# Two attentions and two feed-forward layers: the second attention's order of work in a fixed pattern

## The chip, the cores and the metric

The kernel runs on one core of a Trainium2 chip. A core has TensorE (matrix products, into PSUM), VectorE, ScalarE, GpSimd (called POOL in the rows) and SyncE, which here issues DMAs. Each engine runs its own list of instructions in the order in which the kernel wrote it, and the engines wait for each other by semaphores. The metric is the time of one execution on the device, in microseconds; smaller is better. The runs of the kernel before took 551.40, 551.45 and 552.19 us.

## The reference, cut to what matters

x has 16 batches of 128 rows and 256 columns, the context 16 of 128 by 192. Four blocks follow, each added to x: a one-head cross attention, a feed-forward layer with 64 slots and a GRU, a cross attention with 16 heads and its own feed-forward layer, and a mixture of 8 experts of which each row takes 2. The change is in the third, and in the normalisation and routing that prepare the fourth:

```python
q = (x @ Wq + bq).reshape(B, N, NUM_HEADS, HEAD_DIM)          # 16 heads of 16
k = (y @ Wk + bk).reshape(B, M, NUM_HEADS, HEAD_DIM)
scores = jnp.einsum('bnhd,bmhd->bhnm', q, k) * scale
attn = jax.nn.softmax(scores, axis=-1)
out = jnp.einsum('bhnm,bmhd->bnhd', attn, v).reshape(B, N, IMAGE_DIM)
h = jax.nn.relu(out @ W1 + b1)                                # 512 wide
x = x + h @ W2 + b2
...
scores = softmax(layernorm(x) @ gate_w.T)                     # fourth block: 2 of 8 experts a row
```

## The kernel before, in words

The batches come in four groups (g) of four. The first two blocks and the keys, queries and values of the third are worked group by group, up to about 185 us. Then the second attention runs by units: unit u = 2b + t is half of the heads (t) of batch b, so there are 32 units. For each unit TensorE does a score phase (score1: eight heads at a time against a key matrix spread over the heads), a turn of the eight probability matrices (turn_probs1), and an attend phase (attend1). For each batch it does a hidden phase (hidden1, 256 to 512) and an outputs phase (outputs1, 512 to 256). The same phase names stand in other engines' lists for their share:

- VectorE: shift(u) takes the row maximum of the scores (and for odd units below 16 also subtracts it), divide(b) normalises the attended heads and transposes them, add_outputs(b) adds the feed-forward result to x and takes statistics. gather_stats, norm_x4 and the route_ and early_ steps prepare the experts: row norm, the choice of experts, and the ranks from which the first nine tiles of rows are gathered.
- ScalarE: exp1(u) is the exponential, in eight instructions of one head each with the maximum as bias, or in one instruction where VectorE has subtracted; probs1_turned(u) copies the turned probabilities from PSUM to SBUF; hidden1(b) is the relu, four instructions.
- GpSimd: spread_keys(u) makes the key matrix of a unit, root(g) the inverse root of the variances.

The buffers set some waits. The turned probabilities have one place, banks 4 and 5 of PSUM: turn_probs1(u) waits for the copy of unit u-1, and attend1(u) for the copy of its own unit. Hidden and outputs share bank 7 (FEED), so hidden1(b) waits until VectorE has added the outputs of batch b-1. The scores have two places, by t.

The order of the calls is written out by hand for each engine, about 120 lines for TensorE in the second attention. In the old lists a score stands between other phases nearly everywhere, and the copies of ScalarE stand in changing places between the exponentials.

Of the kernel before, what the change touches and what calls it, by code (L numbers as in the profile page):

```python
# [33 lines left out]
COUNT_AT = 13  # L34
# [34 lines left out]
def build(nc, x_d, ctx_d, ctxT_d, keep_d, fold_d, rows_d, w13_d, w2_d, xh_d, early_d, out_d):  # L69
    with ExitStack() as stack:  # L70
# [229 lines left out]
        ON_ACT = ((0, 1), (1, 0), (1, 1))  # L300
# [68 lines left out]
        def _(pool):  # L369
# [97 lines left out]
            spread_keys(13)  # L467
            spread_keys(14)
            root(0, "xh4")
            spread_keys(15)  # L470
            spread_keys(16)
# [7 lines left out]
            spread_keys(22)  # L479
            spread_keys(23)  # L480
# [5 lines left out]
            spread_keys(29)  # L486
            spread_keys(30)
            root(2, "xh4")
            spread_keys(31)
            fetch(0)  # L490
# [31 lines left out]
        def _(act):  # L522
# [246 lines left out]
            probs1_turned(2)  # L769
            probs1_turned(3)  # L770
            exp1(4)
            hidden1(0)
            probs1_turned(4)
            exp1(5)
            exp1(6)
            probs1_turned(5)
            hidden1(1)
            exp1(7)
            probs1_turned(6)
            exp1(8)  # L780
            probs1_turned(7)
            probs1_turned(8)
            exp1(9)
            hidden1(2)
            probs1_turned(9)
            exp1(10)
            probs1_turned(10)
            exp1(11)
            hidden1(3)
            probs1_turned(11)  # L790
            exp1(12)
            probs1_turned(12)
            exp1(13)
            hidden1(4)
            exp1(14)
            probs1_turned(13)
            hidden1(5)
            rows4_turned(0)
            exp1(15)
            probs1_turned(14)  # L800
            exp1(16)
            probs1_turned(15)
            hidden1(6)
            probs1_turned(16)
            exp1(17)
            exp1(18)
            probs1_turned(17)
            hidden1(7)
            exp1(19)
            probs1_turned(18)  # L810
            exp1(20)
            probs1_turned(19)
# [4 lines left out]
            exp1(22)  # L817
            hidden1(9)
            rows4_turned(1)
            exp1(23)  # L820
            probs1_turned(22)
            exp_gate(0, EB)
            probs1_turned(23)
            exp1(24)
            hidden1(10)
            probs1_turned(24)
            exp1(25)
            exp1(26)
            probs1_turned(25)
            hidden1(11)  # L830
            exp1(27)
            probs1_turned(26)
            hidden1(12)
            exp1(28)
            probs1_turned(27)
# [3 lines left out]
            hot_columns(1, 0)  # L839
            hidden1(13)  # L840
            exp1(30)
            rows4_turned(2)
            probs1_turned(30)
            exp1(31)
            hidden1(14)
            probs1_turned(31)
# [47 lines left out]
        def _(pe):  # L894
# [491 lines left out]
            score1(6)  # L1386
            outputs1(0)
            turn_probs1(5)
            score1(7)
            hidden1(1)  # L1390
            turn_probs1(6)
            score1(8)
            attend1(4)
            attend1(5)
            outputs1(1)
            turn_probs1(7)
            score1(9)
            attend1(6)
            attend1(7)
            turn_probs1(8)  # L1400
            hidden1(2)
            score1(10)
            turn_probs1(9)
            outputs1(2)
            score1(11)
            attend1(8)
            attend1(9)
            turn_probs1(10)
            hidden1(3)
            score1(12)  # L1410
            turn_probs1(11)
            outputs1(3)
            score1(13)
            attend1(10)
            attend1(11)
            turn_probs1(12)
            hidden1(4)
            score1(14)
            turn_probs1(13)
            outputs1(4)  # L1420
            score1(15)
            attend1(12)
            hidden1(5)
            attend1(13)
            turn_x4(0)
            outputs1(5)
            turn_probs1(14)
            score1(16)
            gate_logits(0)
            attend1(14)  # L1430
            turn_probs1(15)
            hidden1(6)
            score1(17)
            turn_probs1(16)
            score1(18)
            attend1(15)
            outputs1(6)
            turn_probs1(17)
            score1(19)
            hidden1(7)  # L1440
            turn_probs1(18)
            attend1(16)
            attend1(17)
            score1(20)
            outputs1(7)
            turn_probs1(19)
            score1(21)
            hidden1(8)
            attend1(18)
            attend1(19)  # L1450
            turn_probs1(20)
            outputs1(8)
            score1(22)
            turn_probs1(21)
            hidden1(9)
# [3 lines left out]
            turn_x4(1)  # L1459
            outputs1(9)  # L1460
            turn_probs1(22)
            gate_logits(1)
            score1(24)
            turn_probs1(23)
            hidden1(10)
            score1(25)
            attend1(22)
            attend1(23)
            turn_probs1(24)
            score1(26)  # L1470
            outputs1(10)
            attend1(24)
            turn_probs1(25)
            hidden1(11)
            score1(27)
            attend1(25)
            outputs1(11)
            turn_probs1(26)
            score1(28)
            hidden1(12)  # L1480
            turn_probs1(27)
            score1(29)
            outputs1(12)
            attend1(26)
            attend1(27)
            count(0)
            turn_probs1(28)
            score1(30)
            turn_probs1(29)
            hidden1(13)  # L1490
            attend1(28)
            attend1(29)
            score1(31)
            turn_x4(2)
            outputs1(13)
            turn_probs1(30)
            gate_logits(2)
            attend1(30)
            hidden1(14)
            turn_probs1(31)  # L1500
            place_early()
            attend1(31)
            outputs1(14)
            hidden1(15)
# [56 lines left out]
        def _(dve):  # L1561
# [42 lines left out]
            def norm_x4(g):  # L1604
                norm(g, X[g], XH4[g], D, "xh4")
# [802 lines left out]
```

## Time and profile before

| what | value |
|---|---|
| runs | 551.40, 551.45, 552.19 us |
| profiled execution | 552.13 us, span on the core 550.3 us |
| mean granted clock of TensorE | 0.999 |
| TensorE busy | 537.7 us, 98% |
| VectorE busy | 283.3 us, 51% |
| ScalarE busy | 253.8 us, 46% |
| GpSimd busy | 168.5 us, 31% |
| chain that ended last | TensorE 95%, ScalarE 2%, VectorE 1% |

The span is the time between the first and the last instruction on the core; the execution's own time has a little around it. A busy share is a mean over stages with different limits, and a busy TensorE isn't one at its peak, because the ends of its matrix products are modelled; the distances between starts are the safer measure. In the timelines a product of two fp32 matrices stands as two records, so the 8 products of a hidden phase are x16.

### The profile page before, as it was taken

How to read it: one execution, taken by the hardware profiler on the slowest of the kernel's cores; microseconds unless marked ns; L12 is line 12 of the kernel's file. 1: busy time of each engine (PE TensorE's matmuls, PEld its weight loads, DVE VectorE, ACT ScalarE, POOL GpSimd, SP SyncE). 2: the span in 40 equal slices, each digit the busy share in tenths (PEclk: the TensorE clock that was granted, in tenths of full speed). 3: DMA queues.
4: the chain of work that ended last, by engine and by line, in shares of the span. 5: the costliest groups of instructions: out<-in, count | busy, mean ns of one | idle time of the engine just before them, and what ended most of it. 6: DMA issues, size and time to landing. Idle time of an engine off the chain costs nothing.

```text
span 550.3 us, 11061 instructions
## 1 busy us (share of the span) xinstructions
PE 537.7 (98%) x3967; PEld 443.9 (81%) x3968; DVE 283.3 (51%) x847; ACT 253.8 (46%) x587; POOL 168.5 (31%) x152
## 2 busy tenths in 40 slices
PE   9999999999999999999999889999999999999995
PEld 7887868777555676767777679999999999999995
DVE  4867676988462776855788865722212121212110
ACT  1344476263346767687787834542121212222221
POOL 2211000002154222332222043344335535454533
PEclk9999999999999999999999999999999999999999
DMA  8940000000110000300470656978688878777733
GB/s 321 403 141 1 2 0 2 0 2 1 38 39 0 2 2 1 116 1 2 150 272 7 229 201 226 303 209 259 211 251 226 258 222 250 228 244 235 241 65 38
DMA packets 28651, 74.30 MB, mean 135 GB/s; under 512 B 5600, under 2 KB 20320, under 8 KB 23360
## 3 DMA queue, kind: packets, MB, share of 16 engines
q1 hardware_dynamic: 18592, 61.87, 31.6%
q0 software_dynamic: 7488, 10.39, 9.8%
q10 hardware_dynamic: 2528, 1.48, 0.9%
q8 instruction: 25, 0.41, 0.3%
q14 instruction: 18, 0.15, 0.1%
HBM read 62.88 MB, written 10.85 MB: 134 GB/s over the span
## 4 chain that ended last, share of the span: by engine, by line
PE 95%; ACT 2%; DVE 1%; issue 1%; POOL 0%; DVEq 0%; POOLq 0%
PE ps L897 65%; PE ps L1193 12%; PE ps L901 11%; PE ps L1041 1%; PE ps L1050 1%; PE ps L1053 1%; ACT ring L617 1%; PE ps L1044 1%; PE ps L981 1%; PE ps L1024 1%; ACT ring L624 1%; ACT ring L658 0%; POOL out_x L422 0%; ACT HF L629 0%; PE ps L1122 0%
## 5 line engine op out<-in xcount | busy, mean ns | idle before, releaser
L897 PE MATMUL ps<-keep,arena 128*128 128x128 f32 (+2 forms) x976 | 114.9, 274 | 0.0
L897 PEld LDWEIGHTS ps<-keep,arena 128*128 128x128 f32 x976 | 112.8, 192 | 1.5 <-issue 1.1
L2014 DVE TENSOR_TENSOR keep<-keep,ps 128x512 f32<-128x512 f32 x39 | 26.8, 687 | 148.0 <-PE ps L897 140.0
L422 POOL DMA_INDIRECT out_x<-arena,row_no x38 | 59.9, 1576 | 102.7 <-DVE row_w L2009 51.5
L1193 PE MATMUL ps<-arena,keep 128*128 x312 | 73.7, 380 | 0.1
L665 ACT COPY keep<-ps 128x256 f32<-128x256 f32 x39 | 14.5, 372 | 105.5 <-PE ps L901 105.5
L381 POOL TENSOR_TENSOR ring<-arena,keep 128x512 f32<-128x512 f32 x32 | 33.4, 1047 | 97.0 <-PE ps L897 79.8
L1193 PEld LDWEIGHTS ps<-arena,keep 128*128 128x128 f32 x312 | 56.4, 190 | 6.6 <-issue 0.3
L617 ACT ACTIVATE ring<-ps,mx 128x128 f32<-128x128 f32 x192 | 52.1, 403 | 6.3 <-DVE mx L1714 6.3
L897 PE MATMUL ps<-ring,arena 128*32 128x128 f32 (+1 forms) x640 | 53.1, 348 | 1.5 <-ACT ring L624 1.4
L373 POOL TENSOR_TENSOR var_x<-var_x,minus_half 128x4 f32<-128x4 f32 x16 | 16.5, 1035 | 115.1 <-DVE var_x L1570 115.1
L897 PE MATMUL ps<-arena,keep 128*128 128x256 f32 (+1 forms) x144 | 44.2, 454 | 0.5 <-ACT arena L571 0.5
L624 ACT COPY ring<-ps 128x1024 f32<-128x1024 f32 x32 | 33.2, 1039 | 16.4 <-PE ps L901 15.9
L669 ACT ACTIVATE keep<-ps 128x512 f32<-128x512 f32 x39 | 23.3, 596 | 35.7 <-PE ps L897 35.6
L1714 DVE TENSOR_REDUCE mx<-ps 128x8 f32<-128x1024 f32 x24 | 29.2, 1216 | 17.9 <-PE ps L897 17.7
L901 PEld LDWEIGHTS ps<-keep,ring 128*128 128x128 f32 x256 | 28.2, 141 | 11.8 <-issue 8.4
L897 PE MATMUL ps<-keep,w_first 128*128 128x128 f32 x320 | 37.7, 275 | 0.0
L897 PEld LDWEIGHTS ps<-keep,w_first 128*128 128x128 f32 x320 | 36.7, 192 | 0.1
L897 PEld LDWEIGHTS ps<-ring,arena 128*32 128x32 f32 (+1 forms) x640 | 22.6, 124 | 17.3 <-issue 14.3
L897 PEld LDWEIGHTS ps<-arena,keep 128*128 128x128 f32 x144 | 26.4, 190 | 12.4 <-issue 9.5
L901 PE MATMUL ps<-keep,ring 128*128 128x128 f32 x256 | 34.2, 277 | 1.4 <-ACT arena L634 1.1
L897 PEld LDWEIGHTS ps<-OT,keep 128*128 128x128 f32 x256 | 29.8, 192 | 4.7 <-issue 3.6
(266 smaller groups left out, 815.1 us busy)
## 6 DMA issues: line engine op xcount, KB each, us to landing
arena<-in_w SPq DMA_DIRECT2D x29, 1024.0 KB, 5.0
w_first<-in_w SPq DMA_DIRECT2D x10, 1024.0 KB, 5.0
arena<-in_w SPq DMA_DIRECT2D x8, 512.0 KB, 7.5
keep<-in_keep SPq DMA_DIRECT2D x1, 3115.0 KB, 20.8
ring<-in_fold SPq DMA_DIRECT2D x1, 2112.0 KB, 12.8
arena<-in_x SPq DMA_DIRECT2D x4, 512.0 KB, 10.6
arena<-in_ctxT SPq DMA_DIRECT2D x4, 512.0 KB, 7.6
arena<-in_ctx SPq DMA_DIRECT2D x4, 384.0 KB, 11.2
```

The costliest lines, as they stand in the source:

```text
L373: pool.tensor_tensor(v[:, :], v[:, :], minus_half[:, :], ALU.pow).then_inc(s["rs_" + name], 1)
L381: pool.tensor_tensor(KB[u % 2], KT[g][:, t, bb * S:(bb + 1) * S].unsqueeze(1).broadcast_to([P, HT4, S]), kept("head_mask").unsqueeze(2).br ...
L422: pool.indirect_dma_start(out=out_d, out_offset=bass.IndirectOffsetOnAxis(ap=rows_at, axis=0), in_=YO[t % DEEP], in_offset=None, compute_o ...
L617: ins = act.activation(PP[u % 2][:, h, :], scores_of(u)[:, h, :], ACT.Exp, bias=mx[u % 2][:, h:h + 1], scale=1.0)
L624: act.copy(PQ[u % 2], ps[:, 4:6, :].rearrange("p t (h n) -> p (t h) n", h=4)).then_inc(s["pt"], 1)
L665: act.copy(XIT[r % 2], XT_PS.rearrange("p (k n) -> p k n", k=KD)).then_inc(xt, 1)
L669: act.activation(HA[r % 2], ps[:, 2 * (r % 2), :], ACT.Silu).then_inc(silu, 1)
L897: ins = pe.matmul(out, w, m, start=(k == 0), stop=(k == len(pairs) - 1))
L901: return pe.transpose(out, t, ident)
L1193: ins = pe.matmul(Y_PS[r % 2], HA[r % 2][:, k * P:(k + 1) * P], w2e[:, bass.ds(at + k * D, D)], start=(k == 0), stop=(k == INTER // P - 1))
L1714: dve.tensor_reduce(mx[u % 2][:, :], scores_of(u), AXX, ALU.max, negate=True).then_inc(s["neg"], 1)
L2014: dve.tensor_tensor(HA[r % 2], HA[r % 2], ps[:, 2 * (r % 2) + 1, :], ALU.mult).then_inc(act_ok, 1)
```

## The change

It has three parts.

1. The order of the second attention is made regular. TensorE does, for every batch, both scores, then both attends of the batch before, hidden of batch b-2, the turn of the even unit, outputs of batch b-2, the turn of the odd unit. ScalarE does the even exponential, the relu of b-2, the odd exponential, then both copies. VectorE does both maxima, divide, add_outputs, with the routing steps between. Around the gate logits of a group the order on ScalarE is both exponentials, a copy, the relu, a copy.
2. norm_x4 of the first three groups moves from VectorE to GpSimd, four instructions each.
3. The one-hot columns of the early ranks move to GpSimd, sixteen instructions. Before, VectorE made the eight of the first choice in one instruction and ScalarE the eight of the second in eight instructions and a pass over all. The count of the early ranks waits for one batch less (COUNT_AT).

```diff
-COUNT_AT = 13
+COUNT_AT = 12
...
-        ON_ACT = ((0, 1), (1, 0), (1, 1))
+        ON_ACT = ((1, 0), (1, 1))
...
+            def norm_x4(g):
+                pool.wait_ge(s["rs_xh4"], g + 1)
+                for t in range(GB):
+                    ins = pool.tensor_scalar(XH4[g][:, t, 0:D], X[g][:, t, 0:D], mv["x", g][:, t, 0:1], var["x", g][:, t:t + 1],
+                                             ALU.subtract, ALU.mult)
+                ins.then_inc(s["xh4"], 1)
+
+            def early_columns(k):
+                pool.wait_ge(cols_known, 1)
+                for b in range(EB):
+                    ins = pool.tensor_scalar(hot_early[k][:, b, :], kept("col_no"), col_early[:, k * EB + b:k * EB + b + 1], None, ALU.is_equal)
+                ins.then_inc(columns_ok[k], 1)
...
+            norm_x4(0)
             spread_keys(16)
...
             spread_keys(31)
+            early_columns(0)
+            early_columns(1)
             fetch(0)
...
-            early_columns(0)
...
-            hot_columns(1, 0)
...
+            hidden1(11)
             exp1(27)
             probs1_turned(26)
+            probs1_turned(27)
+            exp1(28)
             hidden1(12)
```

Three places of the built programs follow; the rows name line, operation, what is written from what, and the shape. ps is PSUM, ring the buffers of probabilities and keys, OT the attended heads, HF the hidden layer, mx the row maxima.

ScalarE before, from the relu of batch 10 to the relu of batch 12 (HF is written by the relu, rows with mx are exponentials, COPY to ring are the turned probabilities; here the copy of unit 24, exponentials 25 and 26, copy 25, the relu, exponential 27, copy 26):

```order
L629 ACTIVATE HF0<-ps,ab1_col 128x128 x4
L624 COPY ring<-ps 128x1024
L617 ACTIVATE ring<-ps,mx1 128x128 x8
L617 ACTIVATE ring<-ps,mx0 128x128 x8
L624 COPY ring<-ps 128x1024
L629 ACTIVATE HF1<-ps,ab1_col 128x128 x4
L617 ACTIVATE ring<-ps,mx1 128x128 x8
L624 COPY ring<-ps 128x1024
L629 ACTIVATE HF0<-ps,ab1_col 128x128 x4
```

ScalarE after, the same stretch (copy 25, exponential 26, the relu, exponential 27, copies 26 and 27, exponential 28):

```order
L647 ACTIVATE HF0<-ps,ab1_col 128x128 x4
L642 COPY ring<-ps 128x1024
L635 ACTIVATE ring<-ps,mx0 128x128 x8
L647 ACTIVATE HF1<-ps,ab1_col 128x128 x4
L635 ACTIVATE ring<-ps,mx1 128x128 x8
L642 COPY ring<-ps 128x1024 x2
L635 ACTIVATE ring<-ps,mx0 128x128 x8
L647 ACTIVATE HF0<-ps,ab1_col 128x128 x4
```

Before, the copies of units 25 and 26 stand apart, each behind one exponential. Now the relu of batch 11 stands between the exponentials of batch 13, and both copies of batch 13 stand together behind its odd exponential.

TensorE before, from the outputs phase of batch 10 (HF0) to the hidden phase of batch 12 (OT0). Rows with 128x512 are scores (x2 is one), 32x128 attends (x8 is one), keep,ring turns, OT hidden, HF outputs:

```order
L897 MATMUL ps<-keep,HF0 128x256 x4
L897 MATMUL ps<-ring,arena 32x128 x8
L901 MATMUL ps<-keep,ring 128x128 x8
L897 MATMUL ps<-OT1,keep 128x128 x8
L897 MATMUL ps<-ring,arena 128x512 x2
L897 MATMUL ps<-ring,arena 32x128 x8
L897 MATMUL ps<-keep,HF1 128x256 x4
L901 MATMUL ps<-keep,ring 128x128 x8
L897 MATMUL ps<-ring,arena 128x512 x2
L897 MATMUL ps<-OT0,keep 128x128 x8
```

TensorE after, from the hidden phase of batch 10 to the hidden phase of batch 11 and the turn behind it:

```order
L914 MATMUL ps<-OT0,keep 128x128 x8
L918 MATMUL ps<-keep,ring 128x128 x8
L914 MATMUL ps<-keep,HF0 128x256 x4
L914 MATMUL ps<-ring,arena 128x512 x4
L914 MATMUL ps<-ring,arena 32x128 x16
L914 MATMUL ps<-OT1,keep 128x128 x8
L918 MATMUL ps<-keep,ring 128x128 x8
L914 MATMUL ps<-keep,HF1 128x256 x4
L918 MATMUL ps<-keep,ring 128x128 x8
```

The two scores stand together (x4), then both attends (x16), and hidden, turn, outputs and turn follow without another phase between.

ScalarE before, at the start of the second attention (the exponential of unit 2, the copy of unit 1, and on to the copy of unit 4):

```order
L617 ACTIVATE ring<-ps,mx0 128x128 x8
L624 COPY ring<-ps 128x1024
L605 COPY arena<-ps 128x64x16
L611 ACTIVATE ring<-ring 128x1024
L624 COPY ring<-ps 128x1024 x2
L617 ACTIVATE ring<-ps,mx0 128x128 x8
L629 ACTIVATE HF0<-ps,ab1_col 128x128 x4
L624 COPY ring<-ps 128x1024
```

ScalarE after, the same place:

```order
L635 ACTIVATE ring<-ps,mx0 128x128 x8
L642 COPY ring<-ps 128x1024
L623 COPY arena<-ps 128x64x16
L629 ACTIVATE ring<-ring 128x1024
L642 COPY ring<-ps 128x1024
L635 ACTIVATE ring<-ps,mx0 128x128 x8
L642 COPY ring<-ps 128x1024
L629 ACTIVATE ring<-ring 128x1024
L647 ACTIVATE HF0<-ps,ab1_col 128x128 x4
L642 COPY ring<-ps 128x1024 x2
```

The copy of unit 3 was the second of the pair (x2) and now stands behind the exponential of unit 4; the exponential of unit 5 stands ahead of the relu of batch 0.

## Rows read from the trace of the kernel before

**Rows 1.** The windows, 300 to 320 us; columns: engines' busy us, granted clock, DMA.
```profile
300.00:320.00 20.00, 16.60 (x184) 12.72 (x180) 15.53 (x51) 14.20 (x38) 1.60 (x2) 1.00 0.45 160
```

**Rows 2.** TensorE's timeline, one batch; columns: start, us, line, tiles, count, idle before.
```profile
201.41 2.14 PE L897 MATMUL ps<-ring,arena 64*128 64x512 f32 x36
203.49 1.09 PE L901 MATMUL ps<-keep,ring 128*128 128x128 f32 x8
204.41 1.95 PE L897 MATMUL ps<-OT,keep 128*128 128x128 f32 x16
206.29 1.13 PE L897 MATMUL ps<-ring,arena 64*128 64x512 f32 x4
207.35 1.09 PE L901 MATMUL ps<-keep,ring 128*128 128x128 f32 x8
208.28 1.90 PE L897 MATMUL ps<-keep,HF 128*128 128x256 f32 x8
210.11 2.14 PE L897 MATMUL ps<-ring,arena 64*128 64x512 f32 x36
```

**Rows 3.** The timeline of all engines, start of the second attention.
```profile
180.09 1.06 ACT L611 ACTIVATE ring<-ring 128x1024 f32<-128x1024 f32 x1
...
181.05 1.01 ACT L624 COPY ring<-ps 128x1024 f32<-128x1024 f32 x1
...
185.46 1.86 PEld L897 LDWEIGHTS ps<-OT,keep 128*128 128x128 f32 x16 [0.20 <-issue]
...
185.52 2.17 ACT L617 ACTIVATE ring<-ps,mx 128x128 f32<-128x128 f32 x8 [1.01 <-DVE mx L1714]
...
188.76 1.13 PE L897 MATMUL ps<-ring,arena 64*128 64x512 f32 x4
...
191.20 2.17 ACT L617 ACTIVATE ring<-ps,mx 128x128 f32<-128x128 f32 x8 [0.36 <-DVE mx L1714]
```

**Rows 4.** ScalarE's timeline, end of the second attention.
```profile
294.41 2.19 ACT L617 ACTIVATE ring<-ps,mx 128x128 f32<-128x128 f32 x8
296.41 1.10 ACT L624 COPY ring<-ps 128x1024 f32<-128x1024 f32 x1
...
306.23 1.12 ACT L629 ACTIVATE HF<-ps,ab_col 128x128 f32<-128x128 f32 x4
...
315.29 1.14 ACT L629 ACTIVATE HF<-ps,ab_col 128x128 f32<-128x128 f32 x4 [0.61 <-PE ps L897]
316.30 1.03 ACT L624 COPY ring<-ps 128x1024 f32<-128x1024 f32 x1
```

**Rows 5.** TensorE's timeline, end of the second attention.
```profile
299.42 1.13 PE L897 MATMUL ps<-ring,arena 64*128 64x512 f32 x4
...
307.40 2.00 PE L897 MATMUL ps<-keep,HF 128*128 128x256 f32 x8 [0.77 <-ACT HF L629]
...
313.20 2.05 PE L897 MATMUL ps<-OT,keep 128*128 128x128 f32 x16
...
317.38 0.65 PE L897 MATMUL ps<-ring,arena 128*32 128x128 f32 x16 [0.87 <-ACT ring L624]
317.95 2.00 PE L897 MATMUL ps<-keep,HF 128*128 128x256 f32 x8
320.63 2.02 PE L897 MATMUL ps<-OT,keep 128*128 128x128 f32 x16 [0.67 <-DVE arena L1738]
322.49 0.38 PE L901 MATMUL ps<-keep 128*128 128x128 f32 x2
323.42 0.41 PE L901 MATMUL ps<-keep 128*128 128x128 f32 x2 [0.55 <-ACT keep L665]
```

**Rows 6.** Groups of instructions, GpSimd of the whole span and VectorE 180 to 320.
```profile
L381 POOL TENSOR_TENSOR ring<-arena,keep 128x512 f32<-128x512 f32 x32 | 33.4, 1047 | 97.0 <-PE ps L897 79.8 <-ACT arena L600 17.2
...
L373 POOL TENSOR_TENSOR var_x<-var_x,minus_half 128x4 f32<-128x4 f32 x16 | 16.5, 1035 | 115.1 <-DVE var_x L1570 115.1
...
L1806 DVE SCALAR_TENSOR_TENSOR routing<-routing 128x64 f32<-128x64 f32 x1 | 0.2, 220 | 0.0
```

More of the change, by code:

```diff
@@ L779, in _ @@
             probs1_turned(6)
+            probs1_turned(7)
             exp1(8)
-            probs1_turned(7)
+            hidden1(2)
+            exp1(9)
             probs1_turned(8)
-            exp1(9)
-            hidden1(2)
             probs1_turned(9)
             exp1(10)
+            hidden1(3)
+            exp1(11)
             probs1_turned(10)
-            exp1(11)
-            hidden1(3)
             probs1_turned(11)
             exp1(12)
+            hidden1(4)
+            exp1(13)
             probs1_turned(12)
-            exp1(13)
-            hidden1(4)
+            probs1_turned(13)
             exp1(14)
-            probs1_turned(13)
+            rows4_turned(0)
             hidden1(5)
-            rows4_turned(0)
             exp1(15)
             probs1_turned(14)
+            probs1_turned(15)
             exp1(16)
-            probs1_turned(15)
+            exp1(17)
+            probs1_turned(16)
             hidden1(6)
-            probs1_turned(16)
-            exp1(17)
+            probs1_turned(17)
             exp1(18)
-            probs1_turned(17)
             hidden1(7)
@@ L1399, in _ @@
             attend1(7)
+            hidden1(2)
             turn_probs1(8)
-            hidden1(2)
+            outputs1(2)
+            turn_probs1(9)
             score1(10)
-            turn_probs1(9)
-            outputs1(2)
             score1(11)
@@ L1407, in _ @@
             attend1(9)
+            hidden1(3)
             turn_probs1(10)
-            hidden1(3)
+            outputs1(3)
+            turn_probs1(11)
             score1(12)
-            turn_probs1(11)
-            outputs1(3)
             score1(13)
@@ L1459, in _ @@
             turn_x4(1)
+            hidden1(9)
+            turn_probs1(22)
             outputs1(9)
-            turn_probs1(22)
-            gate_logits(1)
+            turn_probs1(23)
             score1(24)
-            turn_probs1(23)
-            hidden1(10)
             score1(25)
@@ L1468, in _ @@
             attend1(23)
+            gate_logits(1)
             turn_probs1(24)
+            hidden1(10)
+            turn_probs1(25)
+            outputs1(10)
             score1(26)
-            outputs1(10)
+            score1(27)
             attend1(24)
-            turn_probs1(25)
+            attend1(25)
             hidden1(11)
-            score1(27)
-            attend1(25)
+            turn_probs1(26)
             outputs1(11)
-            turn_probs1(26)
+            turn_probs1(27)
             score1(28)
-            hidden1(12)
-            turn_probs1(27)
             score1(29)
-            outputs1(12)
             attend1(26)
@@ L1486, in _ @@
             count(0)
+            hidden1(12)
             turn_probs1(28)
+            outputs1(12)
+            turn_probs1(29)
             score1(30)
-            turn_probs1(29)
-            hidden1(13)
+            score1(31)
             attend1(28)
             attend1(29)
-            score1(31)
             turn_x4(2)
+            hidden1(13)
+            turn_probs1(30)
             outputs1(13)
[L1496 to L1499, printed above, removed]
             turn_probs1(31)
             place_early()
+            gate_logits(2)
+            hidden1(14)
+            attend1(30)
             attend1(31)
```

130 lines of the change are left out of this document (61 added, 69 removed).

## The prediction

> **What bounds the kernel now.** I read three views, in this order. The windows give, for each stretch, the busy time of every engine: in 300 to 320 us TensorE is busy 16.60 of 20 us at a granted clock of 1.00, and ScalarE 14.20 [rows 1]. So before the change TensorE sets the pace nearly everywhere, with a few us of waiting at the end of the second attention. The timeline of TensorE then shows one batch of the second attention: from the score phase at 201.41 to the one at 210.11 it runs without a gap, 8.70 us, and the phases can be priced from the distances of their starts [rows 2]. The timelines of all engines and of ScalarE show how soon one engine follows another; these distances are the terms below [rows 3 to 5].
>
> I use letters for the phases: S score, A attend, H hidden, T turn of the probabilities, O outputs on TensorE; E exponentials, C the copy of the turned probabilities, F the feed-forward step (relu of the hidden layer) on ScalarE. Prices: S 1.06 (206.29 to 207.35), S with a pair of A 2.07 (201.41 to 203.49, so the pair is 1.01), T 0.93, H 1.88, O 1.83 [rows 2]. From the start of S to the start of its E, with VectorE's row maximum between, 2.44 (188.76 to 191.20) [rows 3]. From H to F 2.09 (313.20 to 315.29), from F to the next ScalarE step 1.01 (315.29 to 316.30), from an eight-part E to the next step 2.00 (294.41 to 296.41), from F to the O that waits for it 1.17 (306.23 to 307.40), from C to the TensorE phase that waits for it 1.08 (316.30 to 317.38) [rows 4, 5]. An odd-numbered unit below 16 has E in one piece, 0.96 to the next step (180.09 to 181.05) [rows 3].
>
> **What decides after the change.** TensorE runs S S A A H T O T for each batch. ScalarE runs E(even), F, E(odd), C(even), C(odd). The turned probabilities have one place in PSUM, so the second T of a batch waits for C(even), and in the new order C(even) stands behind E(odd), which stands behind F, which waits for H. The next S is queued behind that T on TensorE. This closes a ring: T 0.93, S 1.06, S with A A 2.07, H to F 2.09, F 1.01, E(odd) 2.00, C to T 1.08. The sum is 10.24 us a batch where E(odd) is in eight parts, and 9.20 where it is in one piece. E(even) isn't in the ring: it is ready 2.44 + 2.00 = 4.44 after S, F can start only 1.06 + 2.07 + 2.09 = 5.22 after S. TensorE alone would need at most its old 8.70. Between the S at 188.76 and the one at 299.42, twelve batches later, the kernel before took 110.66 us, 9.22 a batch with its three extra jobs [rows 3, 5]. So the new ring is slower than the pace of before from unit 16 on, and about as slow below it, where the old pace is 8.70.
>
> That ScalarE's order costs TensorE time is already in the trace: at 307.40 O waits 0.77 us for an F that stands on ScalarE behind one-hot columns [rows 4, 5]. The Trainium skill says the same in Perfetto Trace Analysis, section Tensor Engine Instruction: ScalarE, VectorE and GpSimd execute strictly first in, first out, and TensorE alone may pull weight loads ahead. The trace agrees by that 0.77; the sum doesn't need the sentence.
>
> **The sum**, from H of batch 0 to the end of H of batch 15; before: 185.46 to 322.49, which is 137.03 us [rows 3, 5].
> - Start. ScalarE now has E(4) ahead of C(3), which the second attend of batch 1 waits for. E(4) starts at 185.52 because it waits for VectorE; C(3) can start at 187.52, that attend at 188.60, and H(0) half a pair later at 189.10: 3.64 late [rows 3].
> - H(0) to S(6): H to F 2.09, F to O 1.17, O 1.83, T 0.93: 6.02.
> - S(6) to S(14), four rings of 9.20: 36.80.
> - S(14) to S(16), with the turn of the first group of rows (eight transposes like T, less about 0.1 since H then follows the same tile shape): 9.20 + 0.85 = 10.05.
> - S(16) to S(18) and S(24) to S(26), where gate logits follow and the order on ScalarE is E E C F C: E(odd) ends its turn 2.44 + 2.00 + 2.00 = 6.44 after S; T(even) starts at about 4.7, H at 5.6, F at 7.6, O at 8.8, the next S at 10.6: 21.20 for both.
> - Three plain rings of 10.24: 30.72. One with the turn of the second group: 11.09.
> - S(28) to S(30): H(12) waits until VectorE has read the counts. Two maxima end about 3.6 after S(28), and six small router steps of 0.22 (with gaps between them) follow [rows 6]; H could start at 3.4, so I take 1.7 of 0 to 2.5: 11.94.
> - S(30) to T(31): 10.24 - 0.93 + 0.85 = 10.16. Then T(31), the early places and gate logits with VectorE's answers, 2.45 (an estimate between T alone, 0.93, and 4); H to F to O 3.26; O to H(15) 2.68 (317.95 to 320.63); H(15) 1.86 (to 322.49) [rows 5]: 10.25.
> The total is 151.86, so the end of the attention moves by +14.8 us.
>
> What lies behind it moves along whole: after 322.49 the trace of before has TensorE waiting for 0.55 once (at 323.42 [rows 5]) and then busy without a break to the end of the expert tiles; no more than that can be given back. Against the profiled execution (552.13 us, span 550.3) the sum is 566.9, against the median of the runs, 551.45, it is 566.3. I take 566.5.
>
> **What costs nothing.** VectorE loses three norms and a pass over eight one-hot columns, ScalarE nine passes over the other eight; neither engine's loss shortens the ring, and the waits near the end of the attention (0.77, 0.87 and 0.67 [rows 5]) are inside the 137.03. GpSimd gains 12 norm pieces of 256 columns and 16 one-hot columns of 128. No row shows either. The nearest are its 128x512 product of 1.05 us and its power of four columns of 1.04 [rows 6]; by columns a one-hot would be 0.3, by the other row 1.05. A norm of four pieces is at most 4.2 us, in a batch of 10 us in which GpSimd has two products; the sixteen one-hots are 5 to 17 us, with about 15 us from the known columns (about 8 after S(28)) to the place where TensorE wants them (23 after S(28)). So 0, with 2 us as the far end; I take 0, as the products' row is the nearer kind of work.
>
> **The rivals.**
> 1. TensorE decides and the change is faster. The pattern has three changes of tile shape a batch (64-row scores, 32-column attends, full-array rest) where the old one had five, and a change shows as 0.20 us in which the weight loads wait [rows 3]. Two fewer in twelve batches is 4.8 us; the waiting of 3.4 us in 300 to 320 and 0.67 behind it goes too [rows 1, 5]: 551.45 - 8.9 = 542.6. It decides if ScalarE's ring is under 8.6 us. It speaks against it that three long ScalarE steps (F, E, C: 4.09 us) must fit between the end of H and the second T, where TensorE has T and O, 2.76. The rule by which this rival goes is in TensorEngine Tiling (Array Packing), section Key Properties: a change of tiling mode drains TensorE. The trace's 0.20 agrees with it.
> 2. GpSimd's pieces are the bound: at 1.3 us for a one-hot (its power row and the columns added) the sixteen take 21 us, 6 beyond the 15: 572.5.
> 3. TensorE's clock falls in the new waits. In 300 to 320 it waited 3.4 us in all and kept 1.00 [rows 1]; the single wait at the start is now 3.6 us long. At the lower of its two levels, 1.2 GHz instead of 2.4, the TensorE part of a batch takes 8.7 us more: 575.
> 4. A smaller loss, because the experts' weights or routing set the start of the tiles and only part of the delay arrives. But TensorE's one wait behind the attention was 0.55 us, for a ScalarE copy; at most that is saved: the time would be 566. Only if my ring is too long does the loss shrink; at 9.6 instead of 10.24 in the later batches it is 5 us less, 561.5.
>
> **How the numbers follow.** The forecast gets 0.80; the faster case 0.05; GpSimd 0.06; the clock 0.03; the smaller loss 0.06, of which a third would come out close to no change. The range of the likeliest case is 563 to 571: 0.2 us on each of twelve rings down, the same up with the 2 us of GpSimd. The 8-in-10 range reaches toward the cases on both sides, to 562 and 573. With 0.2% (1.1 us) as what a measurement of this kernel can tell from no change, faster is 0.05, the same 0.02, slower 0.93.
>
> **What would show it.** In the timeline of TensorE: a wait of about 3.6 us near 185, ended by a ScalarE copy; then in every batch a short wait of O for F, and from unit 19 on a wait of about 1.2 us of the second T, ended by a ScalarE copy; a distance of 9.2 and then 10.2 us from one pair of scores to the next. ScalarE should be nearly full from H's end to the second C and idle after it. It is wrong if the pairs of scores stand 8.6 us apart, if the waits of TensorE name GpSimd's columns or norms, or if the granted clock is under 1.00 in the attention.

## The result, and the profile after

The changed kernel takes 571.3 us, the median of nine runs from 568.18 to 573.25; the kernel before took 551.95 us beside it (ten runs, 551.22 to 552.63). The ratio is 1.0343, with a 95% interval of 1.0318 to 1.0367. The forecast was 566.5 us in a range of 562 to 573. The direction, the ring and its place came out; 4.8 us did not, and they are the lesson of this case.

First the page of the profile: busy time, share of the span and instructions of each engine, and the granted clock of TensorE in 40 slices of 14.3 us.

```profile
PE 542.0 (95%) x3967; PEld 449.0 (79%) x3968; DVE 280.2 (49%) x834; ACT 251.6 (44%) x578; POOL 192.1 (34%) x180
PEclk9999999999999799999999899999999999999999
```

TensorE was 98% busy before and is 95% busy now, in a span that is 20 us longer. The second row has two slices under 9, the 14th (a 7) and the 23rd (an 8): they begin at 185 and 314 us, and the clock fell in both. Next the waits of TensorE in the whole span: who was waited for, us in total, how often, the longest.

```profile
PE ps L918 <- ACT ring L642: 6.6, 8, 1.1
PE ps L914 <- ACT HF L647: 3.7, 11, 0.4
PE ps L914 <- ACT ring L642: 3.5, 1, 3.5
PE ps L918 <- ACT ring L635: 2.5, 2, 1.2
PE ps L914 <- DVE routing L1841: 1.8, 1, 1.8
...
PE ps L914 <- DVE gl L2034: 0.9, 1, 0.9
...
PE ps L1167 <- DVE hot_tile_early L1899: 0.5, 1, 0.5
```

L918 is a turn, L642 ScalarE's copy of the turned probabilities, L635 its exponentials, L647 its relu. Eight turns wait for the copy C, at most 1.1 us each, eleven O wait for F, and one attend waits 3.5 us for C(3). The lines left out are one wait of 1.3 us at the start of the program and three of at most 0.6. GpSimd's new work (L393, L400) stands nowhere.

TensorE's timeline (start, us, line, tiles, count, idle time before and what ended it), at the start of the pattern, from A(3) and H(0) to S(6):

```profile
188.98 1.08 PE L914 MATMUL ps<-ring,arena 128*32 128x128 f32 x16 [3.55 <-ACT ring L642]
189.99 3.79 PE L914 MATMUL ps<-OT,keep 128*128 128x128 f32 x16
...
197.82 3.00 PE L914 MATMUL ps<-ring,arena 64*128 64x512 f32 x40
```

The same view at its end, from S(26) and H(11) past S(28), H(12), T(31) and H(14) to the end of H(15):

```profile
297.50 3.00 PE L914 MATMUL ps<-ring,arena 64*128 64x512 f32 x40
300.42 2.05 PE L914 MATMUL ps<-OT,keep 128*128 128x128 f32 x16
...
303.71 2.00 PE L914 MATMUL ps<-keep,HF 128*128 128x256 f32 x8 [0.36 <-ACT HF L647]
306.77 1.06 PE L918 MATMUL ps<-keep,ring 128*128 128x128 f32 x8 [1.06 <-ACT ring L642]
307.77 3.00 PE L914 MATMUL ps<-ring,arena 64*128 64x512 f32 x40
...
312.88 2.90 PE L914 MATMUL ps<-OT,keep 128*128 128x128 f32 x16 [1.79 <-DVE routing L1841]
...
331.17 1.06 PE L918 MATMUL ps<-keep,ring 128*128 128x128 f32 x8 [1.06 <-ACT ring L642]
332.71 0.56 PE L1167 MATMUL ps<-hot_tile_early,ring 128*128 128x18 bf16 x16 [0.48 <-DVE hot_tile_early L1899]
...
334.72 2.02 PE L914 MATMUL ps<-OT,keep 128*128 128x128 f32 x16 [0.88 <-DVE gl L2034]
...
342.44 0.38 PE L918 MATMUL ps<-keep 128*128 128x128 f32 x2
```

Where before one batch ran without a gap in 8.70 us [rows 2], the second turn now waits 1.06 us behind O (306.77). ScalarE says why, in the same batch:

```profile
299.93 2.18 ACT L635 ACTIVATE ring<-ps,mx 128x128 f32<-128x128 f32 x8 [3.35 <-DVE mx L1731]
302.51 1.14 ACT L647 ACTIVATE HF<-ps,ab_col 128x128 f32<-128x128 f32 x4 [0.40 <-PE ps L914]
303.53 2.20 ACT L635 ACTIVATE ring<-ps,mx 128x128 f32<-128x128 f32 x8
305.53 1.09 ACT L642 COPY ring<-ps 128x1024 f32<-128x1024 f32 x1
```

From F to the end of C(even) ScalarE has no gap, and before F it waits 0.40 us for H: F, E(odd) and C(even) stand in one row between H and the second turn. The end of H(15), at 322.49 before [rows 5], is now at 342.44. What lies behind it takes 228 us in both kernels, so all 20 us arise in the attention. The windows show the clock there (us, busy us of each engine, granted clock in the third column from the right):

```profile
188.00:190.00 2.00, 1.02 (x17) 0.61 (x17) 0.24 (x1) 1.89 (x3) 0.00 (x0) 0.50 0.00 0
190.00:192.00 2.00, 2.00 (x13) 2.00 (x10) 1.63 (x4) 0.00 (x0) 0.00 (x0) 0.50 0.00 0
...
314.00:316.00 2.00, 2.00 (x12) 2.00 (x11) 1.68 (x5) 0.19 (x1) 2.00 (x3) 0.50 0.26 17
```

0.50 is the lower of the two levels, 1.2 GHz. At the start it was reached while TensorE waited; behind the wait of H(12) it was reached only when H(12) was already running, as 312 to 314 still has 0.95. H(0), 1.88 us at the full clock, takes 3.58 here, and H(12) 2.68.

### The profile page after: what moved, and what is told of

Same layout as the page of the kernel before. It is cut to its first block, busy times and chain, and to the rows that moved or that the text cites. A ratio compares the mean times of both kernels' runs of the same rounds, so it can differ in the third digit from the quotient of the medians.

```text
span 570.4 us, 11066 instructions
## 1 busy us (share of the span) xinstructions
PE 542.0 (95%) x3967; PEld 449.0 (79%) x3968; DVE 280.2 (49%) x834; ACT 251.6 (44%) x578; POOL 192.1 (34%) x180
## 4 chain that ended last, share of the span: by engine, by line
PE 87%; ACT 7%; DVE 3%; issue 2%; DVEq 1%; POOL 0%; POOLq 0%
PE ps L914 61%; PE ps L1210 12%; PE ps L918 9%; ACT ring L635 4%; ACT HF L647 1%; PE ps L1058 1%; ACT ring L642 1%; PE ps L1067 1%; DVE mx L1731 1%; PE ps L1070 1%; PE ps L1061 1%; PE ps L998 1%; PE ps L1041 1%; POOL out_x L435 0%; DVE heads_out L1745 0%
## 5 line engine op out<-in xcount | busy, mean ns | idle before, releaser
L635 ACT ACTIVATE ring<-ps,mx 128x128 f32<-128x128 f32 x192 | 52.2, 398 | 24.6 <-DVE mx L1731 24.6
L1210 PEld LDWEIGHTS ps<-arena,keep 128*128 128x128 f32 x312 | 56.4, 190 | 6.7 <-issue 0.6
L914 PE MATMUL ps<-ring,arena 128*32 128x128 f32 (+1 forms) x640 | 49.3, 347 | 3.7 <-ACT ring L642 3.5
L914 PEld LDWEIGHTS ps<-ring,arena 128*32 128x32 f32 (+1 forms) x640 | 24.1, 126 | 25.2 <-issue 12.9
L918 PE MATMUL ps<-keep,ring 128*128 128x128 f32 x256 | 35.1, 282 | 9.1 <-ACT ring L642 6.6
L918 PEld LDWEIGHTS ps<-keep,ring 128*128 128x128 f32 x256 | 29.4, 145 | 16.2 <-issue 13.1
L642 ACT COPY ring<-ps 128x1024 f32<-128x1024 f32 x32 | 33.3, 1042 | 15.8 <-PE ps L918 15.6
L914 PE MATMUL ps<-OT,keep 128*128 128x128 f32 x256 | 34.8, 293 | 3.3 <-DVE routing L1841 1.8
L914 PEld LDWEIGHTS ps<-OT,keep 128*128 128x128 f32 x256 | 32.2, 204 | 5.7 <-issue 4.7
```

The lines of the kernel that those rows point to most:

```text
L635: ins = act.activation(PP[u % 2][:, h, :], scores_of(u)[:, h, :], ACT.Exp, bias=mx[u % 2][:, h:h + 1], scale=1.0)
L642: act.copy(PQ[u % 2], ps[:, 4:6, :].rearrange("p t (h n) -> p (t h) n", h=4)).then_inc(s["pt"], 1)
L914: ins = pe.matmul(out, w, m, start=(k == 0), stop=(k == len(pairs) - 1))
L918: return pe.transpose(out, t, ident)
L1210: ins = pe.matmul(Y_PS[r % 2], HA[r % 2][:, k * P:(k + 1) * P], w2e[:, bass.ds(at + k * D, D)], start=(k == 0), stop=(k == INTER // P - 1))
```

## The experiments

Letters are those of the prediction. "C(3) first" below is the third kernel, which serves as the base of several others because it runs steadily.

**Which part of the change costs: the places.** The kernel before with GpSimd's part alone; VectorE's three norms and the columns on VectorE and ScalarE go.

```diff
 spread_keys(15)
+norm_x4(0)
...
+norm_x4(1)
...
+norm_x4(2)
...
+early_columns(0)
+early_columns(1)
 fetch(0)
```

> The kernel before with only GpSimd's part of the change: the first three groups' norms and all sixteen early one-hot columns on GpSimd, every order on TensorE, ScalarE and VectorE as before. If GpSimd's new work costs nothing on the path (my theory): 550.5 to 552, the ratio to the kernel before 0.997 to 1.001, since the wait of 0.77 us of O(13) for F(13) goes and no new wait takes its place. If GpSimd's pieces are what TensorE waits for (rival): 554 or more, with a wait of the turn of a group of rows or of the early places that GpSimd ends.

Measured: 550.15 us, ratio 0.9965 (0.9948 to 0.9983). TensorE's waits in the attention no longer contain the one for F(13) [rows 5], and no wait names GpSimd. The longest that is left:

```profile
PE ps L914 <- ACT ring L642: 1.2, 2, 0.8
```

GpSimd's part is a small gain, 0.35 us more than the expected range. The wait for F(13) has gone, and so has one of 1.05 us that a turn had for a ScalarE copy in the kernel before:

```profile
310.46 1.06 PE L901 MATMUL ps<-keep,ring 128*128 128x128 f32 x8 [1.05 <-ACT arena L634]
```

The profiled execution of this kernel took 554.49 us and the other six 549.23 to 550.50, so only the attention is read from its trace.

**Which part: the order.** The kernel after with the norms and columns on VectorE (its list here), and out of GpSimd's.

```diff
 add_outputs(4)
+norm_x4(0)
...
 add_outputs(8)
+norm_x4(1)
...
 early_ranks()
+norm_x4(2)
 add_outputs(12)
+early_columns(0)
+early_columns(1)
```

> The kernel after with GpSimd's part undone: the three norms and the sixteen early one-hot columns on VectorE, the new orders kept. If the new order alone makes the loss (my theory): 569 to 573, a ratio of 1.031 to 1.039 to the kernel before, the same rings of 9.15 and 10.27 us. If GpSimd's pieces make part of it (rival): lower than the kernel after by more than 2 us, 569 or less.

Measured: 572.5 us, ratio 1.0362 (1.0340 to 1.0384), the same as after. The order makes the whole loss, and the rival that GpSimd bounds the kernel falls.

**The start.** One line of ScalarE's list.

```diff
-exp1(4)
 probs1_turned(3)
+exp1(4)
 exp1(5)
 hidden1(0)
```

> The kernel after with one line moved: on ScalarE the copy C(3) stands ahead of E(4) again. Theory: the wait of 3.6 us at the start of the fixed pattern goes, and with it the first fall of the clock: H(0) starts near 185.5 instead of 190.0, and S(6) near 193.4 instead of 197.8, so 4.5 us less: 566.8, and the granted clock shows one fall (near 310) instead of two. Rival, that the end of the attention is set by something late in it (routing, the counts): less than 1 us changes. Rival, that the clock falls whatever the start does: H(0) early by 3.6 us only, the fall still there, 568.

Measured: 566.18 us, ratio 1.0263 (1.0249 to 1.0277), five runs within 0.9 us of each other. TensorE's timeline, from H(0) to S(6), and H(12) later:

```profile
185.78 2.05 PE L914 MATMUL ps<-OT,keep 128*128 128x128 f32 x16
...
193.20 3.00 PE L914 MATMUL ps<-ring,arena 64*128 64x512 f32 x40
...
308.18 2.02 PE L914 MATMUL ps<-OT,keep 128*128 128x128 f32 x16 [1.79 <-DVE routing L1841]
```

S(6) is 4.6 us earlier, as the theory had it. But both falls of the clock are gone, not one: H(12) waits 1.79 us as in the kernel after, and runs at the full clock. So that wait can have a fall behind it and need not.

**The clock.** Products of zeros fill TensorE's two longest waits, so that only the clock changes.

```diff
+def fill(n, b):
+    for _ in range(n): mm(bank(b)[:, 0:D], [(blank[:, 0:P], blank[:, 0:D])])
 attend1(2)
+fill(14, FEED)
 attend1(3)
...
 count(0)
+fill(7, 4)
 hidden1(12)
```

> The kernel after with products of zeros on TensorE in its two longest waits: 14 of 128x256 ahead of A(3) and 7 ahead of H(12); their results are not used, the order and all waits stay. Theory: the two falls of the granted clock follow these two waits, so they go: from H(0) to S(6) 6.0 instead of 7.8 us, from S(28) to S(30) 12.0 instead of 13.3, 3.1 us less, 568.2, and less spread between the runs. Rival, that the clock falls for a cause outside these waits: 571 as after, the two falls still there. Rival, that the products themselves get in the way: over 572.

Measured: 571.46 us, ratio 1.0362 (1.0348 to 1.0376), runs within 0.6 us. No gain, yet the clock stayed at 1.00 throughout, and S(6) followed H(0) after 6.09 us. The products were too many: the 14 took 6.25 us, so that H(0) started at 192.04 instead of 189.99. What the clock gave, they took. Hence a second kernel with fill(7, FEED) and fill(3, 4):

> The kernel after with half as many products of zeros in the two waits, 7 ahead of A(3) and 3 ahead of H(12), since one of them took 0.446 us, not 0.236, so that 14 and 7 were longer than the waits themselves. Theory: the clock stays at 1.00, H(0) starts at 190.0 and H(12) 5.1 us after S(28) as in the kernel after, S(6) follows H(0) after 6.1 instead of 7.8 us and S(30) follows H(12) after 7.25 instead of 8.2: 2.7 us less than the kernel after, 568.6, with the runs within 1 us of each other. Rival, the time that the clock takes is hidden later: 571.3.

Measured: 569.5 us, ratio 1.0306 (1.0265 to 1.0347), runs from 568.41 to 570.14. The intervals of the ratios of this kernel and of the kernel after overlap, so the times alone don't settle it; the traces and the spans do. The window of the first stretch (columns as above), and then TensorE's timeline, where blank marks the products:

```profile
190.00:192.00 2.00, 2.00 (x20) 2.00 (x20) 1.59 (x4) 0.30 (x2) 0.00 (x0) 1.00 0.00 0
```

The timeline:

```profile
185.42 3.29 PE L914 MATMUL ps<-blank 128*128 128x256 f32 x14
189.03 0.65 PE L914 MATMUL ps<-ring,arena 128*32 128x128 f32 x16 [0.33 <-ACT ring L642]
189.61 2.05 PE L914 MATMUL ps<-OT,keep 128*128 128x128 f32 x16
...
195.69 2.56 PE L914 MATMUL ps<-ring,arena 64*128 64x512 f32 x24
```

C(3) comes as late as in the kernel after (the attend behind it starts at 189.03 and 188.98), but S(6) 2.1 us earlier, and the end of H(15) is at 339.06 instead of 342.44. So 3.4 us of the profiled run of the kernel after are the clock.

The other runs agree: each has its span and its mean granted clock. Two runs of the kernel after kept the clock, with means of 1.00 and 0.999: they took 568.18 and 568.28 us, spans of 566.4 and 566.5. All its other runs have 0.987 to 0.995 and took 569.1 to 573.25. With 7 and 3 products, five of the six spans are 566.5 to 566.8, where the median span of the kernel after is 569.5: 2.7 to 3.0 less, as expected. The ratio shows less of it, because in three of the six runs the time stands 2.8 us above the span instead of 1.8; why is open.

**Is E(odd) in the ring?** Two kernels on C(3) first change one number and the length of E(odd) with it: 6 puts the odd units 7 to 15 in eight parts too, 32 all odd units in one piece.

```diff
-BIAS_FROM = 16
+BIAS_FROM = 6
```

> The other way: the kernel with C(3) ahead of E(4), and the exponentials of the odd units 7 to 15 in eight parts as well. Theory: the five early rings grow from 9.15 to 10.25 us, 5.4 us more, 571.6, though VectorE does less. Rival, TensorE or VectorE sets the rings: 566 or less.

Measured: 571.09 us, ratio 1.0353 (1.0307 to 1.0399), 4.9 above its base. The five rings from S(6) to S(16) take 52.13 us instead of 46.55, and the plain ones 10.26 instead of 9.15. VectorE does less in this kernel, and it is slower.

> The kernel with C(3) ahead of E(4) (566.2 us), and the exponentials of every odd unit in one piece, also from unit 16 on: ScalarE's odd E takes 0.96 instead of 2.00 us, VectorE subtracts the maximum in a pass more (1.2 us). Theory (E(odd) is a term of the ring): the later rings fall from 10.26 to about 9.2, eight times 1.05, less the 1.3 us that VectorE's pass adds ahead of the counts: 7 us less, 559 (558 to 561). Rival, TensorE or its order sets the rings: no change, 566. Rival, VectorE's passes set them: 567 or more.

Measured: 568.21 us, ratio 1.0287 (1.0246 to 1.0328). The expectation missed by 9 us, and by its number the rival of VectorE's passes fits. But the rings did what the theory said: TensorE's timeline has one of 9.15 where its base had 10.26, the second turn following O at once.

```profile
258.85 3.00 PE L914 MATMUL ps<-ring,arena 64*128 64x512 f32 x40
...
267.00 1.07 PE L918 MATMUL ps<-keep,ring 128*128 128x128 f32 x8
267.99 2.23 PE L914 MATMUL ps<-ring,arena 64*128 64x512 f32 x12
...
306.76 3.76 PE L914 MATMUL ps<-OT,keep 128*128 128x128 f32 x16 [5.40 <-DVE routing L1841]
...
327.21 0.56 PE L1167 MATMUL ps<-hot_tile_early,ring 128*128 128x18 bf16 x16 [2.42 <-DVE hot_tile_early L1899]
```

S(28) comes 5.0 us earlier than in its base, and then H(12) waits 5.40 us for the counts instead of 1.79, and runs at the low clock. VectorE's routing starts with unit 24; it had been hidden by the long rings, and the extra passes made it longer. I had priced these passes at one of them, 1.3 us, and not asked what else the long rings hid. To tell the two apart, one piece only ahead of the routing:

```diff
-BIAS_FROM = 16
+BIAS_FROM = 24
```

> The kernel with C(3) ahead of E(4), the exponentials of the odd units 17, 19, 21 and 23 alone in one piece, ahead of VectorE's routing. One piece for all odd units gave back its gain in a wait of 5.4 us for VectorE's counts. Theory: three rings, S(18) to S(24), shorten by 1.11 us each (the one with gate logits did not), and nothing is given back: 562.9 (562 to 564). Rival, that VectorE's extra passes cost on the path wherever they are: 565 or more.

Measured: 562.42 us, ratio 1.0190 (1.0176 to 1.0205). S(18) to S(24) takes 28.26 instead of 31.61 us, 3.35 less, and the time falls by 3.8. The ring is E(odd)'s, and what took the gain back was VectorE's routing.

**Only C's place, or all three steps?** On C(3) first; the same exchange for units 20, 22, 26 and 28.

```diff
 hidden1(7)
-exp1(19)
 probs1_turned(18)
+exp1(19)
 probs1_turned(19)
...
```

> The kernel with C(3) ahead of E(4), and in five later batches (units 18, 20, 22, 26, 28) ScalarE's C(even) stands ahead of E(odd) instead of behind it. Theory as I hold it now (F, C(even) and E(odd) all stand between the end of H and the second turn, in whatever order, as the second turn waits for the last of them): the rings stay at 10.25 to 10.3, 566 within 0.7. Rival, taken from the words of the prediction (only the place of C behind E costs): the second turn follows O at once, five rings of 9.2, 561.

Measured: 566.29 us, ratio 1.0253 (1.0211 to 1.0295): no change from its base, rings of 10.21 instead of 10.26. ScalarE's timeline:

```profile
265.66 1.14 ACT L647 ACTIVATE HF<-ps,ab_col 128x128 f32<-128x128 f32 x4 [0.41 <-PE ps L914]
266.68 1.03 ACT L642 COPY ring<-ps 128x1024 f32<-128x1024 f32 x1
267.57 2.21 ACT L635 ACTIVATE ring<-ps,mx 128x128 f32<-128x128 f32 x8
```

The copy is 2 us earlier and it helps nothing, as the second turn now waits for E(odd) (L635, in TensorE's timeline):

```profile
269.83 1.09 PE L918 MATMUL ps<-keep,ring 128*128 128x128 f32 x8 [0.98 <-ACT ring L635]
```

It is the row of three steps between H and the turn that costs, not the place of one of them.

**The wait for the counts.** On C(3) first, VectorE reads the counts ahead of the four steps of the routing weights.

```diff
-route_weights(0, EB)
 early_counts()
+route_weights(0, EB)
```

> The kernel with C(3) ahead of E(4), and on VectorE the reading of the counts ahead of the four steps of the routing weights. Theory (H(12) waits for these steps): from S(28) to H(12) 3.9 instead of 5.1 us, so 1.2 us less at the end of the attention, 565.0. Rival, that VectorE's later chain to the early places takes it back: their wait of 0.4 us grows by up to 1.2 and the time stays at 566.2.

Measured: 564.95 us, ratio 1.0243 (1.0227 to 1.0259). H(12) follows S(28) after 3.95 us instead of 5.11, and S(30) after 11.26 instead of 12.42; the wait for the early one-hots stays at 0.4.

**Taking F out of the ring.** If the row of three is the cause, moving F's user away must leave TensorE's own pace. The diff is TensorE's list for one batch; on ScalarE F goes behind C(even), on VectorE add_outputs ahead of divide. The same edit also sets the routing steps, the roots of GpSimd, the first batches and the end anew, so what it says of the ring is read from the plain batches.

```diff
 score1(18)
 score1(19)
 attend1(16)
 attend1(17)
-hidden1(7)
+outputs1(6)
 turn_probs1(18)
-outputs1(7)
+hidden1(7)
 turn_probs1(19)
...
```

> The fixed pattern with the outputs of one batch earlier: TensorE runs S S A O T H T with O of batch b-3 ahead of the even turn (the hidden step H of batch b-2 stays), ScalarE runs E E C F C, so that F has most of a batch until its O and is in no ring; C(3) ahead of E(4), the three norms on VectorE, the one-hot columns on GpSimd, the counts after O of batch 11. Theory: the ring of ScalarE is gone, and what is left is TensorE's own time: 1.92 + 1.01 + 1.84 + 0.93 + 1.79 + 0.97 = 8.46 us a batch, 9.4 with the turn of a group of rows, 9.1 with gate logits or counts; S(6) at 189.1, S(30) near 297, the end of H(15) near 318.5: 18 us less than the kernel with C(3) first, 548 (546.5 to 551). Rival, that a fixed pattern is bound by VectorE or GpSimd as well, or by its changes of tile shape: batches of 9 us and more, 555 or above.

Measured: 551.97 us, ratio 1.0001 (0.9990 to 1.0012). The attention did as expected, the time did not. TensorE's timeline, one batch and the end:

```profile
206.82 3.00 PE L911 MATMUL ps<-ring,arena 64*128 64x512 f32 x40
...
215.22 3.00 PE L911 MATMUL ps<-ring,arena 64*128 64x512 f32 x40
...
317.01 2.02 PE L911 MATMUL ps<-OT,keep 128*128 128x128 f32 x16 [0.60 <-DVE arena L1752]
321.76 0.49 PE L915 MATMUL ps<-keep 128*128 128x128 f32 x2 [2.72 <-DMA keep<-early,row_no]
```

The batch takes 8.40 us, less than the 8.70 of before [rows 2]: the ring is gone. Where E(odd) is in eight parts a plain batch takes 8.71, instead of 10.26 with C(3) first. H(15) starts 3.6 us earlier than before [rows 5]. Then TensorE waits 2.72 us for the first gathered rows, and its clock falls again: the window from 322 to 324 has 0.50, and about 1 us more is lost there. A wait that nobody had to look at before took the gain.

VectorE had written the numbers of these rows only behind the last division, at 314.49. But the kernel before wrote them later still, at 316.79, and had no such wait. GpSimd's timeline has the first gather, before and here:

```profile
318.09 1.19 POOL L409 DMA_INDIRECT keep<-early,row_no  x1 [20.52 <-DVE mark L1903]
```

With later outputs:

```profile
315.82 1.22 POOL L422 DMA_INDIRECT keep<-early,row_no  x1 [8.96 <-DVE mark L1912]
```

Before, the rows were used at 322.49 without a wait, so they came within 4.4 us; here they took 5.9, to 321.76. The DMA engines were busy for 0.05 of the time from 316 to 318 before and for 0.93 here. That this traffic makes the gather longer is likely, but no run changes it alone.

The last kernel mends this, and shortens three batches (VectorE's list, then TensorE's, then the choice of units with eight parts).

```diff
-gate_logits(2)
 early_hot()
-divide(15)
+gate_logits(2)
 early_rows()
+divide(15)
...
-hidden1(14)
 place_early()
+hidden1(14)
...
-return u % 2 == 0 or u >= BIAS_FROM
+return u % 2 == 0 or u == 17 or u >= 24
```

> The pattern with the outputs one batch later, mended where the run of it lost what it had won: it reached the end of the attention 3.65 us earlier than the kernel before, but TensorE then waited 2.7 us for the first gathered rows, whose numbers VectorE wrote at 314.9 only. Now the one-hots of the early places stand ahead of the gate logits on VectorE and the places ahead of H(14) on TensorE, the row numbers ahead of the last division; and the odd units 19, 21 and 23 have their exponentials in one piece (three batches of 8.71 to 8.42 us). Theory: the row numbers are written near 311.5, the rows are there by 318.4, H(15) ends near 318.3 and no wait follows: 3.4 us less than the run of it, 548.5 (547.5 to 550). Rival, that the chain behind (the gathers, the later expert tiles, the adding of the answers) takes as long as it did: 551.5 or more.

Measured: 549.2 us (548.9 to 551.12), ratio 0.9947 (0.9928 to 0.9967), the lowest median here, though its interval overlaps that of GpSimd's part alone (0.9948 to 0.9983); 0.7 us above the expectation. The row numbers are written at 311.91, but the rows now take 7.3 us from the start of the gather at 313.23, and part of the wait stays:

```profile
317.36 2.02 PE L911 MATMUL ps<-OT,keep 128*128 128x128 f32 x16 [0.60 <-DVE arena L1752]
320.55 0.44 PE L915 MATMUL ps<-keep 128*128 128x128 f32 x2 [1.17 <-DMA keep<-early,row_no]
```

## Why the prediction was right, and where not

| step | predicted, us | measured, us |
|---|---|---|
| start, H(0) later | 3.64 | 4.53 |
| H(0) to S(6) | 6.02 | 7.83 |
| S(6) to S(14), four rings | 36.80 | 36.59 |
| S(14) to S(16) | 10.05 | 9.97 |
| S(16) to S(18) and S(24) to S(26) | 21.20 | 21.47 |
| three plain rings | 30.72 | 30.82 |
| S(22) to S(24) | 11.09 | 11.10 |
| S(28) to S(30) | 11.94 | 13.29 |
| S(30) to T(31) | 10.16 | 10.11 |
| T(31) to the end of H(15) | 10.25 | 11.27 |
| sum | 151.9 | 157.0 |

Right: the ring, the steps in it and its two lengths; each plain ring came within 0.06 us of its price, and the second turn waits 1.06 us where about 1.2 was named. That it came so close is in part luck, as errors in the terms cancel: from S to H it took 2.92 us (297.50 to 300.42) where the sum had 3.13, from C(even) to the turn 1.24 (305.53 to 306.77) where it had 1.08, and the turn 1.00 (to 307.77) instead of 0.93. The bias kernels show that E(odd) is a term of it, and the later outputs that without F the ring is gone. Right too: what lies behind the attention moves along whole, GpSimd costs nothing (order only), and TensorE alone would need at most 8.70 us a batch (8.40). The first rival's saving, fewer changes of tile shape, fits what the later outputs show: 0.30 us between 8.70 and 8.40, where two changes of 0.20 had been priced. It could not decide, since the ring was longer.

Loose in the wording: that C(even) costs because it stands behind E(odd). The exchange of the two shows that their order is indifferent.

Wrong in five places; the last cost nothing:
- The clock. The prediction gave the fall a chance of 0.03, because the kernel before had kept 1.00 through 3.4 us of waiting in a stretch of 20 [rows 1]. Those were several waits, the longest of them 1.05 us, at 310.46; the new one is 3.55 us in one piece. The prediction named a granted clock under 1.00 in the attention as what would make it wrong, and the windows have 0.50. It costs 3.4 us of the missing 5.1 in the profiled run: 0.4 in the start, 1.7 between H(0) and S(6), 0.9 in the batch of the counts, and 0.4 in small pieces. The rival's mechanism held in part and its price did not: it had put a whole batch's work at the lower level.
- T(31) to the end: the 2.45 us that I took as an estimate between 0.93 and 4 was 3.55 (331.17 to 334.72), with waits of 0.48 for the early one-hots and 0.88 for VectorE's copy of the gate logits. Near the middle of the bounds was not near enough: 1.0 us, of which 0.3 is among the small pieces above.
- The batch of the counts: H(12) starts 5.11 us after S(28), and 3.4 + 1.7 is 5.1. But an undisturbed ring has H 2.92 us after S, not the 3.13 of the sum, so that 2.2 of it are on top of the ring, not 1.7; C(3) first has 12.42 for this batch at the full clock. That is 0.5 us.
- The start: of the 0.9 us that H(0) came later than forecast, 0.4 is the clock, and 0.3 was there ahead of the pattern: E(4) starts at 185.85 instead of 185.52 [rows 3]. Why is open.
- GpSimd's norm was bounded by "at most 4.2 us" for four pieces and took 4.85 to 5.05. It cost nothing, because the cover named for it was long enough.

The time itself stands 4.8 us above the forecast. It lies beyond the 571 of the likeliest case, which allowed for GpSimd and longer rings, and inside the range only because that was widened toward the rivals: luck more than reckoning. Without the falls of the clock it would have been about 568.2, as the two runs that kept it show, and the other 1.7 us are the terms above.

Open: whether a given wait is followed by a fall. The wait of H(12) is 1.79 us long in the kernel after and with C(3) first, and in the profiled runs only the first has a fall behind it; and two runs of the kernel after, by their means of 1.00 and 0.999, had next to none behind either wait. The falls make part of the spread of 5 us between its runs, as those with filled waits have 0.6 and 1.7; but runs with the same mean of 0.995 took 569.1 and 573.22, and what else spreads them no run shows.

## What to carry to other kernels

Add up, for each batch, the steps that one engine must do between two phases of another; if they don't fit in the time between these phases, an exchange among them won't help, while moving the user of one of them a batch later can. A long ring hides what runs beside it: before a shortening is priced, ask which chain ends second (here VectorE's routing, then the gathered rows), since that is where the gain is given back. And a new single wait of some us on TensorE is priced twice, with the work behind it at the full clock and at the lower one, not with the wait alone.

## What the runs showed of the hardware

- TensorE's clock fell to 0.50 in the 3.55 us wait of the profiled run, and kept that level over the work behind it: H(0) 3.58 us instead of 1.88. With products of zeros in the wait it stayed at 1.00 there.
- A product of two fp32 matrices of 128 x 128 and 128 x 256 took 0.446 us (14 in 6.25).
- Two scores that stand together take 1.92 us, not twice 1.06 [rows 2]: with later outputs, from the scores at 233.11 to O at 235.03.
- GpSimd's norm of 256 columns took 1.24 us a piece and a one-hot of 128 columns 0.61 (groups of instructions of the kernel after, busy us and mean ns):

```profile
L393 POOL TENSOR_SCALAR arena<-arena,mv_x,var_x 128x256 f32<-128x256 f32 x12 | 14.8, 1244 | 0.0
L400 POOL TENSOR_SCALAR ring<-keep,picks_at 128x128 bf16<-128x128 f32 x16 | 9.3, 611 | 0.4 <-DVE picks_at L1851 0.4
```

- A step of VectorE can be held while GpSimd works. In the kernel after a step over 16 integers took 1.41 us and ended within 0.03 us of the end of GpSimd's key product beside it; where GpSimd is idle at that place, in the kernel before and in the order-only kernel, the same step took 0.17. VectorE's timeline of the kernel after:

```profile
315.51 1.41 DVE L1849 TENSOR_SCALAR at_early<-at_early 128x16 int32<-128x16 int32 x1
```

GpSimd beside it:

```profile
315.85 1.04 POOL L381 TENSOR_TENSOR ring<-arena,keep 128x512 f32<-128x512 f32 x1
```

The Trainium skill, page SBUF — State Buffer, section Summary: rules for kernel authors, says that the second of VectorE and GpSimd to issue is blocked until the first has finished, if VectorE is in a mode that uses two ports, or reads two inputs from SBUF while GpSimd reads there. Which mode the step was in, no row shows. With GpSimd's part alone the trace agrees: the product starts at 301.06 and ends at 302.10, the step starts at 301.20 and ends at 302.13. In the kernel after it agrees only in part: when the step started, a norm was running on GpSimd, which ended near 315.88, and the step was held to the end of the product behind it (316.92 and 316.89). It lay off the path here.
